# A fused window-attention and convolution kernel: last column group in two steps and halves, column means by halves, taps' products moved

### What is the reference?

```
xf = patches(x)                               # b, window, patch, 1024
fl = layernorm(xf)                            # over the 1024 of a patch
pv = heads(fl @ Wv_p)                         # 8 heads of 128
pf = softmax(q k^T) pv + dwconv(pv)           # q, k from fl @ Wqk_p
pf = merge(pf) @ Wout_p
ww = softmax(qk of layernorm(pooled(x)))      # between the 4 windows
wv = heads(layernorm(windows(x)) @ Wv_w)      # 16384 to 1024
wf = merge(nondiag(ww) wv + dwconv(wv)) @ Wout_w   # 1024 to 16384
x1 = image(diag(ww) * pf + wf) + x
out = conv3x3(relu(conv3x3(x1, w1, b1)), w2, b2) + x1
```

### Which lines change?

At the front, the column means are computed in two halves of the image instead of four quarters, in two banks; VectorE sums all pixels of two quarters and then centres them. The products that spread the convolution taps, with the copies that ScalarE takes from them, move from between the quarters' means to behind the pooled variance. At the end, the last group of 4 columns becomes two steps (7 and 8) of 2 columns. A load of these steps holds the 2 columns of two heads (`window_out_unit`), as many bytes as before in rows half as long. A transpose there multiplies by `fold`, the sum of the two halves of the identity. Step 8 goes through additions, halos, convolutions and relus by half of the image, each half in banks of its own, and the second convolution of step 7 is done last. The stores go in the order 6, 8, 7.

```diff
+LAST = GROUPS
+LC, UNITS = GC // 2, H // 2
+LATE_CONV1_AT = 3
...
     if i == 0:
         return 0, WS + 1, 2, ((0, 2), (0, 2))
     if i == 1:
         return 2, WS, GC + 1, ((0, GC + 1), (0, GC + 1))
-    if i < GROUPS - 1:
-        return GC * i - 1, WS, GC, ((0, GC), (0, GC))
-    return GC * i - 1, WS, GC + 2, ((0, GC + 2), (0, GC + 1))
+    col, n = step_columns(i)
+    if i < LAST:
+        return col - 1, WS, n, ((0, n), (0, n))
+    return col - 1, WS, n + 2, ((0, n + 2), (0, n + 1))
...
+                last_group = (GROUPS - 1) * H
+                if n < last_group:
+                    sp.dma_start(out_ring[k][:, :], a["wout_w"][n]).then_inc(s_out_slot[k], 16)
+                    return
+                step, u = (n - last_group) // UNITS, (n - last_group) % UNITS
+                two = a["wout_w"][last_group + 2 * u:last_group + 2 * u + 2, :, step * LC * OCOLS:(step + 1) * LC * OCOLS]
+                sp.dma_start(out_ring[k].rearrange("p (e f) -> p e f", e=2), two.rearrange("e p f -> p e f")).then_inc(s_out_slot[k], 16)
...
+            pe.wait_ge(s_meanw, 1)
+            for n in range(2):
+                pe.wait_ge(s_x[2 * n], 16)
+                pe.wait_ge(s_x[2 * n + 1], 16)
                 for f in range(PS):
-                    ins = mm(o, mean_w[:, :], patch_column(x_sb, f)[:, 2 * q:2 * q + 2, :], start=f == 0, stop=f == PS - 1)
+                    ins = mm(tokens(banks[B_MEAN[n]][:, 0:4 * XB]), mean_w[:, :], patch_column(x_sb, f)[:, 4 * n:4 * n + 4, :], start=f == 0, stop=f == PS - 1)
                 ins.then_inc(s_mean, 1)
-            pe.wait_ge(s_meanw, 1)
-            column_means(0)
-            column_means(1)
...
-            def taps_of(j, v):
-                return taps_in[0:C, v, :].rearrange("p (w j c) -> p w j c", w=3, j=3)[:, :, j, :]
-            for at, groups in enumerate(([(odd, 2, 0)], [(odd, 2, 1)], [(even, 0, 0)], [(even, 0, 1)],
-                                         [(even, 2, 0), (odd, 1, 0)], [(even, 1, 0), (odd, 0, 0)])):
-                for k, (w, j, v) in enumerate(groups):
-                    ins = mm(banks[B_ROWS][:, at * 3 * C:(at + 1) * 3 * C].rearrange("p (w c) -> p w c", w=3), w, taps_of(j, v),
-                             start=k == 0, stop=k == len(groups) - 1)
-            ins.then_inc(s_tpe, 1)
-            column_means(2)
-            column_means(3)
...
+            def window_out_unit(i, u):
+                n = (GROUPS - 1) * H + (i - GROUPS + 1) * UNITS + u
+                k = n % len(out_ring)
+                pe.wait_ge(s_out_slot[k], 16 * (n // len(out_ring) + 1))
+                w = out_ring[k]
+                for j in range(2 * LC):
+                    ins = mm(banks[B_OW[i % 2]][WT * j:WT * j + WT, 0:OCOLS], wfT[:, (j // LC) * 4 + u, :],
+                             w[:, OCOLS * j:OCOLS * j + OCOLS], start=u == 0, stop=u == UNITS - 1)
+                ins.then_inc(s_used, 1)
             def window_out_transpose(i):
...
+                    if i >= GROUPS - 1:
+                        ins = mm(banks[B_OT][0:rows, k * P:k * P + P // 2], wf_st[:, i % 2, k * P:k * P + rows], fold[:, :], start=True, stop=True)
+                        continue
...
+            def conv1_half(h):
+                piece = pieces(conv1_part(LAST))[h]
+                n = piece[3]
+                pe.wait_ge(s_hyv, LAST + 1 + h)
+                pe.wait_ge(s_hza, LAST)
+                for k, src, shift in taps:
+                    for m, moving in enumerate(windows(src, piece[:4], shift)):
+                        g = 2 * h + m
+                        ins = mm(banks[B_C1X][32 * g:32 * g + 32, 0:n * 2 * BL], toep_beside[:, k, :], moving, start=k == 0, stop=k == 4)
+                ins.then_inc(s_c1x, 1)
+                for k, src, shift in taps:
+                    rows = slice(0, P if k < 4 else P // 2)
+                    ins = mm(banks[B_C1_HALF[h]][:, 0:n * RB], toep[rows, 0, k, :], flat(columns(src, *piece[:4], shift, rows)), start=k == 0, stop=k == 4)
+                ins.then_inc(s_c1, 1)
+            def conv2_half(h):
+                piece = pieces(conv2_part(LAST))[h]
+                o = banks[B_C2_HALF[h]][:, 0:piece[3] * RB]
+                pe.wait_ge(s_z, LAST + 1 + h)
+                for kw in range(3):
+                    mm(o, toep[:, 1, kw, :], flat(columns(z_sb, *piece[:4], kw - 1)), start=kw == 0, stop=False)
+                pe.wait_ge(s_hzv, LAST + 1 + h)
+                mm(o, toep[0:96, 1, 3, :], flat(columns(halo_z, *piece[:4], 0, slice(0, 96))), start=False, stop=True).then_inc(s_c2, 1)
+            for i in range(GROUPS - 1):
...
-            window_out_transpose(GROUPS - 1)
-            conv2(GROUPS - 2)
-            conv1(GROUPS - 1)
-            conv2(GROUPS - 1)
+            conv2(LAST - 3)
+            window_out_unit(LAST - 1, 0)
+            window_out_transpose(LAST - 2)
+            window_out_unit(LAST - 1, 1)
+            window_out_unit(LAST - 1, 2)
+            conv1(LAST - 2)
+            window_out_unit(LAST - 1, 3)
+            window_out_unit(LAST, 0)
+            window_out_transpose(LAST - 1)
+            window_out_unit(LAST, 1)
+            conv2(LAST - 2)
+            window_out_unit(LAST, 2)
+            window_out_unit(LAST, 3)
+            conv1_beside(LAST - 1)
+            window_out_transpose(LAST)
+            conv1_main(LAST - 1)
+            conv1_half(0)
+            conv1_half(1)
+            conv2_half(0)
+            conv2_half(1)
+            conv2(LAST - 1)
...
-            squares(0)
-            squares(1)
-            act.wait_ge(s_tpe, 1)
-            af(taps_on[:, :, :].rearrange("p v k -> p (v k)"), banks[B_TAPS][:, 0:2 * 9 * C], ACT.Copy).then_inc(s_tcp, 1)
-            squares(2)
-            squares(3)
+            for n in range(2):
+                squares(2 * n)
+                squares(2 * n + 1)
+                af(mean_s[:, n * 4 * XB:(n + 1) * 4 * XB], banks[B_MEAN[n]][:, 0:4 * XB], ACT.Copy).then_inc(s_meanc, 1)
...
+            def relu_half(h):
+                col, stride, wins, n, h0, _ = pieces(conv1_part(LAST))[h]
+                act.wait_ge(s_c1x, LAST + 1 + h)
+                relu_beside((col, stride, wins, n, h0, 0)).then_inc(s_hza, 1)
+                act.wait_ge(s_c1, LAST + 1 + h)
+                af(flat(columns(z_sb, col, stride, wins, n)), banks[B_C1_HALF[h]][:, 0:n * RB], ACT.Relu, bias=conv_const(0)).then_inc(s_z, 1)
...
+                if i == LAST - 1:
+                    copy_out(LAST)
+                    halo_y_above_half(0)
                 relu(i)
+            halo_y_above_half(1)
+            for h in range(2):
+                relu_half(h)
...
+            def centre(n):
+                dve.wait_ge(s_mean, n + 1)
+                for q in range(2 * n, 2 * n + 2):
+                    v.tensor_tensor(out=quarter(xc, q), in0=quarter(x_sb, q), in1=per_patch(banks[B_MEAN[n]], q % 2 * 2 * XB),
+                                    op=ALU.subtract).then_inc(s_cent, 1)
+            sums(0)
+            sums(1)
+            centre(0)
+            sums(2)
+            sums(3)
+            centre(1)
+            dve.wait_ge(s_meanc, 2)
...
+            def last_half(h):
+                at = step_columns(LAST)
+                dve.wait_ge(s_oT, LAST + 1)
+                add_half(LAST, h).then_inc(s_y, 1)
+                dve.wait_ge(s_y, LAST + 1 + h)
+                done(v.tensor_copy(own(halves(halo_y, *at, 0, slice(32, 64)), 0)[:, h], own(halves(y_sb, *at, 0, slice(0, 32)), 1)[:, h]))
+                dve.wait_ge(s_hya, LAST + 1 + h)
+                flat_half = "p w r -> p (w r)"
+                v.tensor_copy(halves(halo_y, *at, -1, slice(64, P))[:, h].rearrange(flat_half),
+                              halves(halo_y, *at, 0, slice(0, 64))[:, h].rearrange(flat_half)).then_inc(s_hyv, 1)
...
-                if 0 < i and i != GROUPS - 2:
-                    finish(i)
+                if i < LAST - 1:
+                    halo_z_shift(i)
+                if 0 < i < LAST - 2:
+                    finish(i, i)
+            finish(LAST - 2, LAST - 2)
+            for h in range(2):
+                last_half(h)
+            halo_z_shift(LAST - 1)
+            for h in range(2):
+                dve.wait_ge(s_hza, LAST + 1 + h)
+                shift_halo_z(pieces(conv1_part(LAST))[h][:4], s_hzv)
+            for h in range(2):
+                finish_half(h)
+            finish(LAST - 1, LAST + 1)
```

More of the change, by code:

```diff
@@ L533, in _ @@
                 out_ring_load(n)
-            for i in range(GROUPS - 2, GROUPS):
+            for i in (LAST - 2, LAST, LAST - 1):
                 store(sp, s_st[0], i)
-            sp.wait_ge(s_st[0], 16 * (finished(GROUPS - 1) - finished(GROUPS - 3)))
+            sp.wait_ge(s_st[0], 16 * (finished(LAST) - finished(LAST - 3)))
         @block.gpsimd
@@ L636, in _ @@
                 pool.sem_inc(s_res, 1)
-            for i in range(1, GROUPS - 2):
+            for i in range(1, LAST - 2):
                 store(pool, s_st[1], i)
```

(119 more changed lines are left out.)

68 lines of the change are left out of this document (20 added, 48 removed).

### What did one profiled run look like?

One profiled execution on the slowest core, in us unless ns is written; L12 is line 12 of the kernel. 1 busy time (PEld: TensorE's weight loads), 2 busy tenths in 40 slices (PEclk: granted clock), 3 DMA queues, 4 the chain that ended last, 5 costly groups with the idle time before them and its releaser, 6 DMA issues.

```text
span 442.0 us, 8036 instructions; the slowest of 8 cores (437.4 to 442.0 us)
## 1 busy us (share of the span) xinstructions
PE 377.4 (85%) x3282; PEld 269.8 (61%) x3282; DVE 225.8 (51%) x501; ACT 147.3 (33%) x418; POOL 44.2 (10%) x84
## 2 busy tenths in 40 slices
PE   3986995999899959989969979939769969959976
PEld 3973773686677737756657659537735835826542
DVE  1589945618649148075363381974264072272221
ACT  1269541216143132132321331424254332342222
POOL 7430000000000000000000000700320020023000
PEclk9798996899999988999969998959899988998999
DMA  7999999999999999999999999999999999999901
GB/s 227 331 347 317 315 323 341 340 320 317 341 336 329 315 338 333 341 308 341 334 335 315 337 333 334 303 334 339 327 339 339 322 339 334 342 330 325 311 25 34
DMA packets 35637, 138.07 MB, mean 312 GB/s; under 512 B 4032, under 2 KB 4720, under 8 KB 35088
## 3 DMA queue, kind: packets, MB, share of 16 engines
q1 hardware_dynamic: 35264, 136.85, 93.7%
q0 software_dynamic: 272, 0.69, 0.4%
q10 hardware_dynamic: 64, 0.02, 0.0%
HBM read 136.49 MB, written 1.05 MB: 311 GB/s over the span
## 4 chain that ended last, share of the span: by engine, by line
PE 45%; DMA 30%; DVE 19%; ACT 3%; issue 2%; SPq 0%; DVEq 0%; ACTq 0%
DMA ring<-in_w_k 21%; PE pb L698 15%; DMA out_ring<-in_wout_w 7%; PE pb L893 7%; DVE acc L1344 5%; PE pb L760 4%; PE pb L935 3%; PE pb L905 2%; DVE y_sb L1441 2%; PE pb L658 2%; PE pb L946 2%; PE pb L772 2%; PE pb L751 2%; DVE out_p_lo L1368 2%; DMA x_sb<-in_x 1%
## 5 line engine op out<-in xcount | busy, mean ns | idle before, releaser
L760 PE MATMUL pb<-ring,xs 128*32 128x256 f32 x1024 | 68.1, 400 | 0.0
L1344 DVE SCALAR_TENSOR_TENSOR acc<-vT,consts,acc 128x528 f32<-128x528 f32 (+1 forms) x64 | 56.6, 884 | 1.7
L698 PE MATMUL pb<-fl_hi,w_hi 128*128 128x512 f32 (+1 forms) x176 | 45.0, 401 | 3.9 <-DVE o_sb L1361 2.6
L760 PEld LDWEIGHTS pb<-ring,xs 128*32 128x32 f32 x1024 | 29.7, 113 | 23.6 <-issue 8.6
L905 PE MATMUL pb<-out_ring,wfT 128*32 128x320 f32 x512 | 40.5, 441 | 3.3 <-DMA out_ring<-in_wout_w 3.3
L1332 DVE TENSOR_REDUCE st<-pb 80x4 f32<-80x512 f32 x8 | 5.5, 687 | 73.5 <-PE pb L731 73.5
L698 PE MATMUL pb<-fl_hi,ring_lo 128*128 128x512 f32 (+1 forms) x192 | 43.0, 367 | 0.0
L698 PEld LDWEIGHTS pb<-fl_hi,w_hi 128*128 128x128 f32 x176 | 32.2, 204 | 17.5 <-issue 7.4
L1294 DVE TENSOR_TENSOR ring_lo<-ring,w_hi 128x1024 fp32r<-128x1024 f32 x22 | 26.7, 1222 | 28.3 <-ACT w_hi L1006 28.3
L698 PE MATMUL pb<-fl_lo,w_hi 128*128 128x512 f32 (+1 forms) x176 | 39.1, 364 | 0.0
L698 PEld LDWEIGHTS pb<-fl_hi,ring_lo 128*128 128x128 f32 x192 | 34.6, 193 | 5.1
(11 more groups left out here) (206 smaller groups left out, 559.5 us busy)
## 6 DMA issues: line engine op xcount, KB each, us to landing
ring<-in_wv_w SPq DMA_DIRECT2D x128, 512.0 KB, 18.5
out_ring<-in_wout_w SPq DMA_DIRECT2D x64, 640.0 KB, 17.9
ring<-in_wqk_w SPq DMA_DIRECT2D x16, 512.0 KB, 18.6
ring<-in_w_k SPq DMA_DIRECT2D x8, 512.0 KB, 18.0
ring<-in_w_q SPq DMA_DIRECT2D x8, 512.0 KB, 17.1
ring<-in_w_v SPq DMA_DIRECT2D x8, 512.0 KB, 17.4
out_p<-in_wout_p SPq DMA_DIRECT2D x4, 1024.0 KB, 14.3
x_sb<-in_x SPq DMA_DIRECT2D x4, 512.0 KB, 7.8
```

Source lines behind the costliest of these rows:

```text
L698: ins = mm(o, w[:, f * D:f * D + D], t[:, f, :].rearrange("p (g t) -> p g t", t=GT)[:, :, tok], start=k == 0 and f == 0, stop=k == 2 and f ...
L760: ins = mm(banks[B_WV][WT * j:WT * j + WT, 0:256], xs[:, q % (2 * PER_HEAD), :], w[:, 256 * j:256 * j + 256], start=q == 0, stop=q == WVW - 1)
L1344: done(v.scalar_tensor_tensor(out=fo, in0=fi, scalar=consts[:, DWP + t:DWP + t + 1], in1=fo, op0=ALU.mult, op1=ALU.add))
```

### What were the times without the change?

| | us |
|---|---|
| time, median of 3 runs (lowest, highest) | 444.39 (443.44, 445.63) |
| the profiled execution's own time | 443.75 |
| its span, slowest core (all cores 437.4 to 442.0) | 442.0 |
| TensorE busy (matmul) | 377.4 |
| VectorE, ScalarE, GpSimd busy | 225.8, 147.3, 44.2 |
| bytes moved | 138.07 MB, 312 GB/s over the span |

### What happened to the run time?

The edit cost 0.83% of the run time.

| | before | after |
|---|---|---|
| time, median (lowest, highest), 20 runs each | 444.6 us (442.12, 456.71) | 447.47 us (445.71, 457.71) |
| ratio to before | | 1.0083, 95% interval 1.0062 to 1.0104 |
| the profiled execution's span, slowest core | 442.0 | 443.6 |
| mean span of the 8 cores | 439.4 | 442.4 |
| last bytes of `Wout_w` in, mean of the cores | 422.7 | 422.9 |

The kernel became slower by 0.83%, 3.7 us (2.8 to 4.6). Ratios, and mean spans over several executions, leave out the few executions in which the cores of one die ran longer at a lower granted clock, as in the 456.71 and 457.71 us above. The last bytes arrive as before; TensorE is done with them 4.4 us later, and then needs 1.3 us less to the end.

What follows compares the result with a forecast made beforehand. The prediction took the stream of weights to bound the kernel almost to its end. Its terms summed as 444.4 - 0.7 (front) + 0.8 (tail) = 444.5 us; it forecast 444.3 us, range 440.8 to 447.0.

Steps and rivals of the forecast that it cites:

- the tail's starting point: Kernel's end: last head's products start at 425.83 us; before, the end at 442.0 comes 16.2 us behind the last weights.
- The tail's own size: Behind the last weights: passes stay at 0.193 us below 256 columns, tail ends at 17.0 instead of 16.2 us, +0.8 us.
- ScalarE's small relus: In the tail: the first half waits for six small relus, 1.6 us in a row, to 4.8 us.
- The front: Start of kernel: query-key products begin some 5 us sooner, closing the thin spot in the weight stream, -0.7 us.
- Rows of half the length: Loads of the last steps: splitting a load into rows of half the length costs nothing.
- the strongest way to the slower side: Tail: four engine hops per half unhidden (about 1 us), half rows slow last 8 loads by a tenth of 15.6; about 447 us.

### Why was the prediction wrong?

The main cause: the change lengthens TensorE's own queue ahead of the last products with `Wout_w`, so that TensorE, and no longer the stream of weights, sets their end. The last bytes came at 422.9 us as before (422.7), yet the last product was done at 428.3 us instead of 423.9, on the mean of the cores. Two places in TensorE's order make up most of the loss. In the changed kernel the second convolution of group 6 stands ahead of the last two products, and the first convolution of group 5 three heads earlier than before. With both back in their places the changed kernel took 1.0008 of before, where unedited it took 1.0078 on the same chip (446.4 and 449.6 us).

The last stage can be added up from the start of the first convolution of group 4, ahead of which TensorE waits 4.7 us in every kernel. Before, it took 28.5 us from there to the last product, of which TensorE waited 1.4 us for weights. The change adds 1.93 us (the second convolution of group 6, which had lain in the wait for the halo rows behind the last product), 0.83 us (the transposes of step 7), 1.03 us (a wait for halo rows, since the first convolution of group 5 comes earlier) and three times 0.19 us (the fifth tap of each first convolution now loads 64 rows; its ten passes go from 2.36 to 2.55 us). 28.5 - 1.4 + 1.93 + 0.83 + 1.03 + 0.57 = 31.5 us. With the new last stage alone 31.5 was measured, with the whole change 32.0 and 31.7; the excess lies on two cores (34.5 and 32.7 us in the first trace), and on the first of them the granted clock was 0.50 in 394 to 402 us. With the second convolution of group 6 put behind again it took 29.6 us, with both moves back 28.4: steps of 1.9 and 1.2 us, for terms of 1.93 and 1.03. From the last product to the end the new tail takes 1.3 us less.

Point by point:

- The step that failed is the tail's starting point. The prediction hung the tail on the arrival of the last weights, and took the start of the last product (425.83 us) as given. That held before; the diff puts one convolution and one set of transposes ahead of the last two products, and a wait further ahead, and the sum had no term for them. The last product came 4.4 us later, 3.5 us of that in the last stage, by the terms above.
- The tail's own size was wrong as well, by the pace of a pass. The prediction took 0.193 us, the pace of the weight loads at 256 columns, as a floor. At 128 columns six weight loads took 0.74 us, 0.123 us each, and at 192 columns 0.95 us, 0.158 each. So the tail from the start of the last product, forecast to grow from 16.2 to 17.0 us, fell to 14.9 (428.74 to 443.63 on the slowest core). The wait for ScalarE's small relus came, with 0.97 us.
- The front was to give 0.7 us: the first window products some 5 us sooner, and so no thin spot in the stream at 38 to 44 us (270 and 308 GB/s). Both were read on the slowest core, where they stand worst. On the mean of the cores 322 and 341 GB/s were moved there before, so there was next to nothing to win, and the first window products began at 34.7 us instead of 34.8. VectorE reached the last instructions ahead of them 1.7 us sooner, and lost that in three of these, 1.27 us having become 2.96. From there on VectorE was later than before (it finished the low parts `fl_lo` at 52.4 us instead of 49.3), the next load of `w_k` was issued at 55.0 us instead of 53.0, and a thinner spot came at 52 to 56 us (272 GB/s for 292). By 60 us the cores had been sent 18.4 MB on average instead of 18.5. With the changed front alone the ratio was 0.9979 (0.9956 to 1.0001), so a gain of 0.7 us isn't excluded by the time, but the stream shows no source for it.
- Rows of half the length were taken as free, and were: the last bytes came as before, while the strongest way to the slower side had 1.6 us for them. That way's time, 447 us, was met by luck: neither of its two terms is what made the kernel slower.
- The sum came to 444.5 us, and the forecast stood at 444.3; the 0.2 us have no term.

What stays open: the traces of the whole change give the last stage 1.8 to 2.2 us, and the timed loss is 3.5 to 3.7 us (2.3 to 4.6 with both intervals), while the new last stage alone lost 2.0 (0.7 to 3.2) on another chip. The rest, 1.3 to 1.9 us, is not placed. It lies ahead of the last stage, and it shows in the mean span of the cores, so it isn't the chance of the slowest one: on one chip the whole change made it 3.2 us longer, 1.8 of that in the last stage, and with both moves back it was 0.3 us longer although the last stage was 0.4 shorter (the last stage of the kernel before is known from one trace, on the first chip). On the other chip nothing is left over: the new last stage alone made the mean span 1.7 us longer, all of it in the last stage, the front alone 0.4 shorter, and the changed kernel with one convolution put behind 0.8 longer, with 0.9 in the last stage. That kernel has the new front and the new tail, which speaks against an interplay of the two and for a front that costs about 1 us on some chips. It isn't shown, as the unedited change did not run on that chip, and the front alone ran on no other.

### What carries over to other kernels?

Work on the engine that ends last is free only in the slot where that engine waits: before moving it, list the engine's queue from the last empty stretch to the end and add up what each order puts ahead of the last consumer of the stream. At the end of a stream the bound changes hands within a few us: here the last product ended 1.2 us behind the last bytes before, with 1.4 us of waiting for weights ahead of it, and 5.4 us behind them after, with none. Splitting the last step to shorten the tail pays only its own part (1.3 us here), and the pieces it pushes forward are paid in full.

A thin spot in a stream, or the start of a stage, is compared on the mean of the cores: the slowest core of one trace and the slowest of another are different cores, and the start of the first window products differed by 4.2 us between the cores of the first trace (32.6 to 36.8).

### What did the runs show of the hardware?

Some instructions of VectorE take about twice their time while GpSimd works on the Toeplitz matrices. In the kernel before, core 1, the same addition takes 0.42 us without and 0.94 us beside GpSimd, and the pooled image's instructions, with GpSimd done at 24.8 us, take 0.42:

```profile
11.37 0.42 DVE L1227 TENSOR_TENSOR sum<-sum 128x256 f32<-128x256 f32 x1
17.50 1.19 POOL L602 TENSOR_TENSOR toep_tmp<-taps_on,is_row 128x384 f32<-128x384 f32 x1
18.02 0.94 DVE L1227 TENSOR_TENSOR sum<-sum 128x256 f32<-128x256 f32 x1
31.45 0.42 DVE L1279 TENSOR_TENSOR pl<-pl,plstd 128x256 f32<-128x256 f32 x1
31.91 0.42 DVE L1280 TENSOR_TENSOR pl<-pl,consts 128x256 f32<-128x256 f32 x1
35.10 1.38 DVE L1286 TENSOR_SCALAR fl_hi<-xc,consts 128x256 fp32r<-128x256 f32 x4
```

and the kernel after, core 1:

```profile
30.58 0.92 DVE L1389 TENSOR_TENSOR pl<-pl,plstd 128x256 f32<-128x256 f32 x1
31.30 0.90 POOL L621 TENSOR_TENSOR toep_tmp<-taps_on,is_row 128x384 f32<-128x384 f32 x1
31.53 0.94 DVE L1390 TENSOR_TENSOR pl<-pl,consts 128x256 f32<-128x256 f32 x1
...
37.21 3.30 DVE L1396 TENSOR_SCALAR fl_hi<-xc,consts 128x256 fp32r<-128x256 f32 x4
```

0.42 us became 0.92, and four scalings went from 1.38 to 3.30 us, on all eight cores. Not every instruction is slowed: a sum over 128x512 took 0.69 us at 17.30 us beside GpSimd and 0.68 at 10.65. The copy of the taps that starts GpSimd was moved behind the pooled variance, and with it about 10 us of GpSimd's work from under the column sums to over VectorE's longest chain. On the mean of the cores VectorE starts the reciprocal ahead of the three `pl` instructions at 31.2 us instead of 33.0; the three take 2.96 us instead of 1.27, and the lead is gone. The slower instructions are measured; that GpSimd is what slows them is read from rows that coincide, as no run had GpSimd out of the way. The Trainium skill, "SBUF — State Buffer", section "Who interferes with whom", says that a VectorE instruction with two SBUF inputs contends with a GpSimd instruction that reads SBUF; the `pl` rows above agree, with 0.92 us for 0.42.

The pace of a float32 pass with a weight load of 128 x 128 falls with the columns below 256. The kernel after, slowest core, six loads each for passes of 256, 128, 96 and 192 columns:

```profile
410.03 1.16 PEld L967 LDWEIGHTS pb<-y_sb,toep 128*128 128x128 f32 x6
430.76 0.74 PEld L967 LDWEIGHTS pb<-y_sb,toep 128*128 128x128 f32 x6
436.04 0.74 PEld L995 LDWEIGHTS pb<-y_sb,toep 128*128 128x128 f32 x6
437.49 0.95 PEld L1004 LDWEIGHTS pb<-z_sb,toep 128*128 128x128 f32 x6
```

That is 0.193 us at 256 columns, 0.158 at 192, and 0.123 at 128 and at 96. At 512 columns it was 0.43 us, from one load's start to the next in the kernel before.

The clock can fall at an empty wait near the end. In the kernel before with the second convolution of group 6 moved out of the wait for halo rows, that wait stood empty for 2.24 to 2.25 us on all eight cores. On core 5 the granted clock was 1.00 in 428 to 430 us, 0.53 in 430 to 432 and 0.50, the level of 1.2 GHz, in 432 to 436. Four of the 8 cores needed 17 to 18.4 us from the last product to the end; the other four stayed at 1.00 and needed 15.5. With the convolution in that wait all cores of the kernel before needed 15.5 us. It is no warrant: with the changed front and the old last stage, one core that had waited 2.15 us for its last weights stood at 0.50 in 430 to 432 us, in the middle of that convolution, and needed 16.5. The Trainium skill, "TensorE: Matmul & The Clock Gate", section "What's actually happening", has the throttled state as the default one, which activity releases; this trace agrees, as on core 5 0.50 followed the empty wait and 1.00 came back in 438 to 441 us.
